# Router steps over eight heads, values and first scores among the query chunks, one VectorE operation for a rotation's two products

**Trace summary.** How to read it: one execution, slowest core, us unless ns; L and a number is a source line. 1 busy time by engine, 2 the same in 40 slices (tenths; PEclk the granted TensorE clock), 3 DMA queues, 4 the chain that set the end, 5 groups by cost and what they waited for, 6 DMA issues and landing times.

```text
span 1541.4 us, 29609 instructions
## 1 busy us (share of the span) xinstructions
PE 1318.2 (86%) x9791; PEld 900.5 (58%) x9791; DVE 1318.8 (86%) x3096; ACT 783.7 (51%) x2179; POOL 857.4 (56%) x1058
## 2 busy tenths in 40 slices
PE   3479998999889898989998899889998529999960
PEld 0136665666566565656665666666565418888850
DVE  5698898889988988998899889987787468999968
ACT  3147626743773476257526743773486234444430
POOL 0365457566756665576557576756675040156555
PEclk7799999999999999999999999999999859999985
DMA  6530040123003210411140033004231163244437
GB/s 229 170 76 1 19 100 22 32 76 90 29 8 101 62 32 21 103 44 32 54 96 18 32 84 83 25 5 111 52 138 30 58 192 93 82 130 125 128 102 269
DMA packets 78640, 121.32 MB, mean 79 GB/s; under 512 B 11695, under 2 KB 49714, under 8 KB 77372
## 3 DMA queue, kind: packets, MB, share of 16 engines
q1 hardware_dynamic: 66588, 96.18, 22.9%
q0 software_dynamic: 7680, 19.06, 3.7%
q10 hardware_dynamic: 4224, 4.19, 0.8%
HBM read 49.96 MB, written 29.57 MB: 52 GB/s over the span
## 4 chain that ended last, share of the span: by engine, by line
PE 37%; DVE 30%; ACT 11%; issue 11%; POOL 7%; DMA 2%; POOLq 1%; SPq 1%; DVEq 0%
PE ps L1234 10%; PE ps L1236 9%; PE ps L1235 9%; ACT pr L669 6%; PE ps L1330 5%; DVE qk_lo L895 5%; POOL results L621 5%; DVE negm L908 4%; DVE turn L890 3%; ACT pt_hi L676 3%; DVE pt_lo L919 2%; DVE rt L887 2%; ACT qk_hi L681 1%; DVE v_lo L900 1%; POOL carry L362 1%
## 5 line engine op out<-in xcount | busy, mean ns | idle before, releaser
L535 POOL TENSOR_TENSOR pr<-pr,rinv 128x512 f32<-128x512 f32 (+3 forms) x512 | 360.7, 734 | 257.0 <-DVE rinv L913 257.0
L669 ACT ACTIVATE pr<-ps,negm 128x512 f32<-128x512 f32 (+3 forms) x512 | 268.9, 540 | 111.8 <-DVE negm L908 111.5
L525 POOL TENSOR_TENSOR rt<-rt 128x512 f32<-128x512 f32 x160 | 216.4, 1360 | 188.6 <-DMA rt<-turn 188.0
L676 ACT ACTIVATE pt_hi<-ps 128x512 f16<-128x512 f32 (+1 forms) x384 | 174.8, 528 | 117.6 <-PE ps L1330 116.7
L655 ACT CAST qk_hi<-rt 128x512 f16<-128x512 f32 x160 | 98.8, 622 | 251.3 <-POOL rt L525 251.3
L919 DVE SCALAR_TENSOR_TENSOR pt_lo<-ps,pt_hi 128x512 f16<-128x512 f32 (+1 forms) x384 | 215.1, 593 | 10.2 <-ACT pt_hi L676 4.9
L908 DVE TENSOR_REDUCE negm<-ps 128x1 f32<-128x512 f32 (+3 forms) x512 | 221.8, 478 | 0.0
L1234 PE MATMUL ps<-qk_hi 128*128 128x512 f16 (+3 forms) x512 | 155.2, 303 | 48.4 <-ACT pr L669 43.8
L1330 PE MATMUL ps<-ident,pr 128*128 128x128 f32 x1280 | 163.5, 274 | 18.3 <-DVE pt_lo L919 13.8
L895 DVE TENSOR_TENSOR qk_lo<-rt,qk_hi 128x512 f16<-128x512 f32 x160 | 144.7, 904 | 26.6 <-ACT qk_hi L655 26.6
L1330 PEld LDWEIGHTS ps<-ident,pr 128*128 128x128 f32 x1280 | 139.3, 141 | 27.6 <-issue 15.3
(11 more groups left out here) (196 smaller groups left out, 3166.9 us busy)
## 6 DMA issues: line engine op xcount, KB each, us to landing
rt<-turn SPq DMA_DIRECT2D x320, 128.0 KB, 2.3
xt<-expert_in SPq DMA_DIRECT2D x80, 130.0 KB, 2.1
yk<-results SPq DMA_DIRECT2D x16, 512.0 KB, 6.5
stage<-w_t SPq DMA_DIRECT2D x4, 1408.0 KB
expert_in<-hm_b SPq DMA_DIRECT2D x8, 512.0 KB, 5.3
xt<-expert_in SPq DMA_DIRECT2D x32, 128.0 KB, 2.1
out<-yo ACTq DMA_DIRECT2D x8, 512.0 KB, 5.3
xs<-x SPq DMA_DIRECT2D x1, 3584.0 KB, 13.0
```

Of the source, the lines that this page charges most:

```text
L525: nc.gpsimd.tensor_tensor(rt1[:, r, :], rt1[:, r, :], rt2[:, r, :], ALU.subtract).then_inc(qk_rotated, 1)
L535: last = nc.gpsimd.tensor_tensor(p, p, rinv[:, slot, i:i + 1].to_broadcast([128, w]), ALU.mult)
L669: nc.scalar.activation(pr[:, slot, P_AT[i]:P_AT[i] + w], ps[:, bank, col:col + w], ACT.Exp, bias=negm[:, slot, i:i + 1], accum_out=rsum[:, ...
L676: nc.scalar.activation(pt_hi[:, h % 2, at:at + w], ps[:, bank, 0:w], ACT.Copy, scale=PSCALE).then_inc(probs_t_hi, 1)
```

**Starting point.**

| | before |
|---|---|
| median of 3 runs | 1542.56 us (1540.34 to 1543.39) |
| profiled execution | 1543.03 us, span 1541.4 us |
| TensorE busy | 1318.2 us (86%) |
| VectorE busy | 1318.8 us (86%) |
| ScalarE busy | 783.7 us (51%) |
| GpSimd busy | 857.4 us (56%) |
| chain that ended last, by engine | PE 37%, DVE 30%, ACT 11%, issue 11%, POOL 7% |

**Computes.**

```python
h = _layernorm(x) * (1 + ca) + sa
q, k, v = h @ Wq.T, h @ Wk.T, h @ Wv.T          # heads of 128
q, k = _rope(q), _rope(k)
attn = softmax(where(causal, -inf, q @ k.T / sqrt(128)))
x = x + ga * ((attn @ v) @ Wo.T)
h = _layernorm(x) * (1 + cb) + sb
probs = softmax(h @ gate_w.T)                    # 15 experts
weights, indices = top_k(probs, 2)
y = sum over i of swiglu(h, w1[i], w3[i], w2[i]) * combine[:, i]
x = x + gb * (y + swiglu(h, sw1, sw3, sw2))
```

**Patch.** VectorE's two products of a rotation become one operation that reads the PSUM chunk twice by a broadcast and writes both halves of one tile. Value products follow the chunks 6, 8, 10 and 12, scores of heads 0 to 2 the chunks 11, 14 and 17, in TensorE's order and in step on the other engines; the three PSUM banks of chunks and values go round in that order. Remainders of the last four chunks are made in heads 1, 2, 3 and 7, and ScalarE rounds the last two in heads 0 and 1. The output projection runs one head ahead. The second layer norm's normalisation moves from VectorE to ScalarE as scale and bias, with the bias made on GpSimd. The router's VectorE work is cut into pieces for the heads 8 to 15, and its scatter moves into the next projection phase. The diff, cut to its core:

```diff
-        turn = sb("turn", [128, RSLOTS, S], fp32, p1)
-        rt1 = sb("rt1", [128, RSLOTS, S], fp32, p1)
+        rot = sb("rot", [128, RSLOTS, 2, S], fp32, p1)
+        rt1, turn = rot[:, :, 0, :], rot[:, :, 1, :]
...
-        LN2_AT, LN1_AT, SCATTER_AT = 4, 10, 10
+        LN2_AT, LN1_AT, COUNT_AT = 4, 10, 13
...
+        V_AT = {6: 0, 8: 1, 10: 2, 12: 3}
+        S_AT = {11: 0, 14: 1, 17: 2}
+        ROT_AT = {1: 16, 2: 17, 3: 18, 7: 19}
+        UNITS = []
+        for n in range(6, NQK):
+            UNITS.append((n, None))
+            if n in V_AT:
+                UNITS.append((None, V_AT[n]))
+        Q_POS = {n: q for q, (n, m) in enumerate(UNITS) if m is None}
+        V_POS = {m: q for q, (n, m) in enumerate(UNITS) if m is not None}
+
         def chunk_bank(n):
-            return n % 3 if n < 6 else 5 + n % 3
+            return n % 3 if n < 6 else 5 + Q_POS[n] % 3
+
+        def value_bank(m):
+            return 5 + V_POS[m] % 3
...
+            def mean_shift(b):
+
+                nc.gpsimd.tensor_scalar(nmean[:, :], mv[:, :, 0], -1.0, 1.0, ALU.mult, ALU.mult).then_inc(mean_negated, 1)
+                pool.wait_ge(mean_negated, b + 1)
+                pool.wait_ge(rstd_set, ln2_s(b) + 1)
+                nc.gpsimd.tensor_tensor(shift[:, :], nmean[:, :], rstd[:, :], ALU.mult).then_inc(shift_set, 1)
...
+                if b > 1:
+                    begin_scatter(b - 2)
                 for n in range(NKV - 1 if b > 0 else 0, NQK):
                     rope_sum(b, n)
+                    if b > 1 and 0 <= n - 3 < 2 * TT:
+                        scatter(n - 3)
                     if n == 4 and b + 1 < B:
                         inverse_std(ln1_s(b + 1))
-                    if n == 16:
+                    if n == 12:
                         normalise(b, 0)
-                if b > 0:
-                    x_add(b - 1, 0)
-                normalise(b, 1)
-                if b > 0:
-                    x_add(b - 1, 1)
+                    if n == 15:
+                        normalise(b, 1)
+                    if b > 0 and n in (17, 18):
+                        x_add(b - 1, n - 17)
                 normalise(b, 2)
...
-                        if h == SCATTER_AT:
-                            begin_scatter(b - 1)
-                        for j in {10: (0,), 11: (1,), 12: (2,), 13: (3, 4), 14: (5, 6), 15: (7,)}.get(h, ()):
-                            scatter(j)
...
+            def normalise(b, i):
+
+                act.wait_ge(rstd_set, ln2_s(b) + 1)
+                act.wait_ge(shift_set, b + 1)
+                nc.scalar.activation(xn[:, i, :], xs[:, b * TT + i, :], ACT.Identity, bias=shift[:, i:i + 1],
+                                     scale=rstd[:, i:i + 1]).then_inc(xn_set, 1)
...
-                for n in range(17):
+                for n in range(NQK - 2):
                     rot_hi(b, n)
-                    if n == 13:
-                        exps(b, 0)
-                exps(b, 1)
-                values_hi(b, 0)
-                rot_hi(b, 17)
-                values_hi(b, 1)
-                rot_hi(b, 18)
-                values_hi(b, 2)
-                exps(b, 2)
-                rot_hi(b, 19)
-                values_hi(b, 3)
+                    if n + 2 in V_AT:
+                        values_hi(b, V_AT[n + 2])
+                    if n + 2 in S_AT:
+                        exps(b, S_AT[n + 2])
                 transposed_p(b, 0)
...
+                    if b > 0 and h in (1, 2):
+                        normalise(b - 1, 2 * h - 2)
+                        normalise(b - 1, 2 * h - 1)
+                    if h < 2:
+                        rot_hi(b, NQK - 2 + h)
...
-                nc.vector.tensor_tensor(rt1[:, r, :], ps[:, chunk_bank(n), :], ropes[:, 0, :], ALU.mult)
                 if N >= RSLOTS:
                     dve.wait_ge(swapped[r], N // RSLOTS * 32)
-                nc.vector.tensor_tensor(turn[:, r, :], ps[:, chunk_bank(n), :], ropes[:, 1, :],
-                                        ALU.mult).then_inc(rope_products, 1)
+                nc.vector.tensor_tensor(rot[:, r, :, :], ps[:, chunk_bank(n), :].unsqueeze(1).to_broadcast([128, 2, S]),
+                                        ropes[:, :, :], ALU.mult).then_inc(rope_products, 1)
...
+                    if n == 18 and b > 0:
+                        residual(b - 1)
                     rot_products(b, n)
                     if b + 1 < B:
                         if n == 4:
@@ -949,25 +975,12 @@
                             modulate_first_rest(b + 1, n - 8)
                         if 7 <= n < 7 + TT:
                             modulate_first(b + 1, n - 7)
-                    if n == 16:
-                        maxima(b, 0)
-                    if n == 18:
-                        inverse(b, 0)
-                    if n == 19:
-                        maxima(b, 1)
-                if b > 0:
-                    residual(b - 1)
-                rot_lo(b, 16)
-                values_lo(b, 0)
-                inverse(b, 1)
-                rot_lo(b, 17)
-                values_lo(b, 1)
-                rot_lo(b, 18)
-                values_lo(b, 2)
-                maxima(b, 2)
-                rot_lo(b, 19)
-                values_lo(b, 3)
-                inverse(b, 2)
+                    if n - 1 in V_AT:
+                        values_lo(b, V_AT[n - 1])
+                    if n in S_AT:
+                        maxima(b, S_AT[n])
+                    if n - 1 in S_AT:
+                        inverse(b, S_AT[n - 1])
                 transposed_p(b, 0)
...
-                        if h in (1, 2):
-                            normalise(b - 1, 2 * h - 2)
-                            normalise(b - 1, 2 * h - 1)
                         if h == LN2_AT + 2:
                             router_logits(b - 1)
-                        if h == LN2_AT + 3:
+                        if h == COUNT_AT - 5:
                             router_choice(b - 1)
-                        if h == LN2_AT + 4:
-                            router_marks(b - 1)
-                        if h == LN2_AT + 5:
+                        if h == COUNT_AT - 4:
+                            router_weights(b - 1)
+                        if h == COUNT_AT - 3:
+                            router_marks(b - 1, 0)
+                        if h == COUNT_AT - 2:
+                            router_marks(b - 1, 1)
+                        if h == COUNT_AT - 1:
+                            router_hot(b - 1)
+                        if h == COUNT_AT:
                             expert_rows(b - 1)
+                        if h == COUNT_AT + 1:
                             router_rows(b - 1)
+                        if h == COUNT_AT + 2:
+                            router_idxs(b - 1)
+                    if h in ROT_AT:
+                        rot_lo(b, ROT_AT[h])
...
+            def unit_free(b, q):
+
+                if q >= 3:
+                    n, m = UNITS[q - 3]
+                    if m is None:
+                        pe.wait_ge(rope_products, b * NQK + n + 1)
+                    else:
+                        pe.wait_ge(v_lo_set, b * TT + m + 1)
+                elif q == 0 and b > 0:
+                    pe.wait_ge(probs_t_lo, b * NH * PTB)
+                elif b > 0:
+                    pe.wait_ge(head_lo_set, b * NH + q - 2)
...
-                        project_out(b - 1, n - NKV)
+                        for h in (0, 1) if n == NKV else (n - NKV + 1,):
+                            if h < NH:
+                                project_out(b - 1, h)
                     project(b, n)
-                    if n == 15:
-                        scores(b, 0)
-                    if n == 18:
-                        scores(b, 1)
-                project_v(b, 0)
-                project_v(b, 1)
-                scores(b, 2)
-                project_v(b, 2)
+                    if n in V_AT:
+                        project_v(b, V_AT[n])
+                    if n in S_AT:
+                        scores(b, S_AT[n])
                 transpose_p(b, 0)
-                project_v(b, 3)
```

More of the change, by code:

```diff
@@ L123, in adaln_moe_kernel @@
         vare = sb("vare", [128, TT], fp32, p1)
+        nmean = sb("nmean", [128, TT], fp32, p1)
+        shift = sb("shift", [128, TT], fp32, p1)
         cst = sb("cst", [128, 2, TT], fp32, p1)
@@ L214, in adaln_moe_kernel @@
         xn_set = sem("xn_set")
+        mean_negated, shift_set = sem("mean_negated"), sem("shift_set")
         ln1_scaled, ln1_done = sem("ln1_scaled"), sem("ln1_done")
@@ L577, in attention @@
                             inverse_std(ln2_s(b - 1))
+                            mean_shift(b - 1)
                         if h == 2 and b > 1:
@@ L595, in _ @@
                 attention(b)
+            begin_scatter(B - 2)
+            for j in range(2 * TT):
+                scatter(j)
             end_scatter(B - 2)
@@ L658, in values_hi @@
                 act.wait_ge(v_product, b * TT + (m + 1))
```

(38 more changed lines are left out.)

**Estimate beforehand.** TensorE was taken to bound the kernel, with only its idle time to win. Router -20, tail of the projections -16, fused product -2 and ScalarE's load +7 sum to -31 us: 1511 us predicted, range 1488 to 1532.

**Outcome.** New time over old: 0.9744, so faster.

The changed kernel took 1501.97 us (median of 4 runs, 1497.55 to 1504.14) against 1541.45 us (4 runs, 1539.31 to 1543.39): 0.9744 of the time before, 95% interval 0.9728 to 0.976. The difference of the medians is 39.5 us; the forecast was 31.

A forecast was written before the change was run, and what follows sets the result against it.

The forecast's parts named there:

- the bound is TensorE: Nearly one batch: TensorE busy 126.0 of 135 us; its idle time is the most the change can win.
- The router's spread: Heads 7 to 9: spreading the router's VectorE pieces over eight heads returns 2.8 of 4.4 us, in seven batches: -20 us.
- The cut for pieces that would not fit a head: Heads 8 to 15: each router piece is about 1 us, near a head's slack, so 2.8 of 4.4 us expected.
- The scatters: Moved to the projections, where GpSimd has 18 us free; no cost was counted.
- The tail of the projections: Only TensorE's idle time there can come back: about 2 of 3.5 us, in eight batches: -16 us.
- The fused product: Rotations in the projections: about 0.07 us saved a pair, nearly all beside a busy TensorE; 2 us counted, for the first batch.
- ScalarE's added work: Heads 0 to 2: four normalisations a batch and two roundings on ScalarE cost 1 us a batch: +7 us.
- The way to a slower kernel: Projection chunks: VectorE makes TensorE wait 1 us more at each of ten insertions; +5 us net, 1548 us; slower: chance 0.07.

**Why the sum held, and which of its terms did not.**

**The main cause: the router's VectorE work was crowded into three heads, and spreading it took away TensorE's idle time there.** With the router's part alone put on the kernel before, it took 1518.3 us in place of 1541.6 (ratio 0.9847, 0.983 to 0.9863); with everything but the router's part, 1532.2 us. In the trace of batch 2, the end of head 7 to the end of head 10 took 20.81 us before and 15.85 after, with TensorE idle for 4.38 and 0.38 us. Together the parts gave 0.9744, more than the product of the two alone (0.9784, some 6 us). The traces show where most of that comes from: with the router packed beside the other changes, the step from head 7 to head 8 took 7.31 us in place of 6.71, 4.2 us in seven batches, as the remainder of chunk 19 now stands behind head 7 too.

**That the bound is TensorE, and that its idle time is all there is to win: right.** Its busy time did not move (1318.2 and 1316.5 us). In batch 7 of the changed kernel, the projections ran with TensorE busy 60.1 of 60.1 us.

**The router's spread, forecast at 2.8 of 4.4 us a batch, 20 us: right in kind, too small.** With that part alone, the heads of batches 1 to 6 fell from 78.5 to 74.1 us, all of the 4.4 us, and those of batch 7 from 77.6 to 71.4: 32.8 us in all. The three crowded steps gave 4.9 us and only one later step lost 0.5. The cut for pieces that would not fit a head had no ground in the rows. Of the VectorE pieces, one product of 60 columns took 0.97 us in seven of eight batches before and 0.21 us after; another of the same size took 0.22 us before and 1.10 us in seven of eight batches after, so it isn't shorter pieces that emptied these heads.

**The scatters, put down as free because GpSimd has 18 us to spare among the projections: wrong.** All eight stand there now, where two or three did. That cost 9.6 us beside the old order of the projections and 9.0 us beside the new one (batches 2 to 6, 61.0 to 62.5 us with the scatters back in the heads and 62.4 to 64.4 in the changed kernel); 3.0 of the 9.0 are TensorE at half its clock in two batches, and three more profiles of the new order with all eight scatters, each with another difference, put the cost at 5.6 to 7.3 us. Batch 1, which has no scatter there, did not differ, and neither did batch 7, which has its eight but no first layer norm of a next batch beside them. Spare time in a sum doesn't help a chain: each chunk goes from VectorE by DMA to GpSimd and ScalarE, the values' rounding stands in ScalarE's order behind those of the chunks, and TensorE waits for the values' remainders, 11.4 us in seven waits after the change and 6.7 in eight with the scatters back in the heads. That the way from the scatter to TensorE leads through GpSimd's and ScalarE's order was argued from the order of the work; that the scatters cost time, and that this wait grew, was measured.

**The tail of the projections, forecast at 2 us a batch, 16 us: right in kind, too small before the scatters' cost.** With the router's pieces and the scatters back in their old heads, the projections of batches 1 to 7 took 429.5 us, against 455.6 before: 26.2 us, of which the fused product, alone in the old order, had brought 4. With the scatters among them 17.2 us were left, and 4.6 in batch 0. The forecast had read one batch: TensorE was idle for 3.46 us in its projections, but for 4.67, 4.90 and 4.83 us in the next three.

**The fused product, forecast at 2 us: small, as said, but what it was worth depended on the order.** Alone on the kernel before it brought 5.4 us (ratio 0.9966, 0.9952 to 0.998). Taken out of the changed kernel it cost nothing that can be measured (1503.0 us against 1502.0).

**ScalarE's added work, forecast at +7 us: this step failed. It named the wrong engine, and too little for what was lost at that place.** The step from head 0 to head 1 did grow, from 5.61 us to 7.45 on average, 12.9 us in all, but because of GpSimd: the division of head 2 stood behind the sums of the last two query chunks, and the first of these waited for its DMA. The division had stood there before the change too, and GpSimd had then idled 1.54 us for its input in batch 2. What moved was the work in front of it, the scores and exponentials of head 2, so that now it was ready and had to wait. With that division moved ahead of them and ScalarE's work left as it was, every such step was 5.62 us again and the kernel took 1489.35 us. What is left in heads 0 to 4, for ScalarE's work and all else that was moved there, is small: steps of 5.62, 5.22, 4.98 and 5.83 us in that run, against 5.61, 5.15, 5.15 and 5.39 before, 0.35 us a batch. With the normalisation back on VectorE the changed kernel was slower, 1510.1 us.

**The way to a slower kernel, VectorE holding TensorE up at each of ten insertions: did not happen, and its +5 us does not come out of its terms.** Ten waits of 1 us in each of eight batches are 80 us, which with the other terms makes +49, and ten in all make -21. TensorE's idle time in the projections of batches 1 to 7 fell from 28.7 to 13.0 us.

So the sum came near by errors that cancel: the router was put 12.8 us too low, the projections without the scatters 11.6 too low (18 for 29.6, batch 0 and the fused product included), while the scatters' 9.0 us were left out and the heads lost 15.3 us (531.4 for 516.1 with the router's part alone) in place of 7. That the total, 39.5 us, lay in the range and 8.5 us from the 31 forecast is in part luck: the kinds of the two gains were right, and their shortfall of 24 us met 17 us of losses that the forecast had not seen.

The Trainium skill's page "PSUM — Partial Sum Buffer", section "Engine vs sequencer instructions", states that the queues of ScalarE, VectorE and GpSimd are strictly first in, first out. The trace agrees: GpSimd idled 2.29 us for one chunk's DMA at 379.6 us, with a division ready behind it since 377.9. The Trainium skill's page "SBUF — State Buffer", section "SBUF: two separate sides", says that GpSimd and a VectorE operation with two SBUF inputs take one shared port pair in turn, for a whole instruction. The two products of 60 columns, both of SBUF tiles, fit that. Before the change the first took 0.97 us in the seven batches where a division of GpSimd's had begun 0.15 us earlier, and 0.21 us in the last, with no GpSimd work beside it; after it, the second took 1.10 us in seven batches beside such a division and 0.22 us in the last without one. No run here was made to separate this from other causes.

**What to carry to other kernels.**

First read, stretch by stretch, where the bounding engine idles, and count all of it as the prize: the 4.4 us a batch of the crowded heads came back whole. Read more than one batch, as the others idled longer. Then, for every piece that is moved, look at what stands behind it in its new engine's order, not at that engine's free time: the scatters cost up to 9 us though GpSimd had a third of its time free there. Look also at the pieces that stay where they are while their inputs come earlier: one such division cost 13 us. Where a change of order ends with a step that got longer, look for the one ready instruction behind a waiting one; here moving a line was worth 12.6 us.

**What the runs showed of the hardware that was not expected.**

TensorE's granted clock fell to half after some of its waits of about 2 us between long busy stretches. In the changed kernel it waited from 343.4 us to 345.5 for a remainder of the values, ran at the full 2.4 GHz at first, and then at 1.2 GHz, half of it:

```profile
343.40:345.50 2.10, 0.00 (x0) 0.00 (x0) 2.10 (x5) 0.62 (x1) 1.79 (x2) 1.00 0.37 88
345.50:346.80 1.30, 1.26 (x6) 0.60 (x7) 1.21 (x2) 0.00 (x0) 0.35 (x1) 1.00 0.56 162
346.80:348.00 1.20, 1.20 (x7) 0.78 (x6) 1.20 (x3) 0.85 (x2) 1.04 (x2) 0.50 0.00 0
348.00:349.40 1.40, 1.40 (x8) 0.98 (x7) 0.99 (x2) 0.36 (x1) 0.86 (x1) 0.50 0.56 130
349.40:351.80 2.40, 2.40 (x12) 1.01 (x10) 0.48 (x1) 0.00 (x0) 1.14 (x1) 0.83 0.35 89
```

A matmul of 256 columns began every 0.11 us at the full clock (341.28, 341.39, 341.50) and every 0.215 us here. The step from head 0 to head 1 shows the same: 8.67 and 8.06 us in the two batches with a mean granted clock of 0.80 and 0.79, but 6.71 to 7.88 in the five with 1.00. A wait can so cost more than its length, and the length alone did not decide whether it does: in this one execution the clock fell after waits of 1.74, 2.14, 2.26 and 2.65 us, and stayed at 1.00 after others of 1.52, 2.17, 2.21, 2.47 and 2.70 us. The crowded heads before, with 4.4 us of idle time in shorter pieces over 20.8 us, kept 1.00.
